# One block for a graph layer and the attention behind it: no meeting of the engines between, the flag made and loaded sooner, the last peaks ahead of the last norm's transposes

## The chip, the cores and the metric

The kernel runs on one core of one Trainium2 chip. The metric is the device time of one execution in microseconds (us), as the median over runs. Engines are named as in the profile: PE is TensorE (PEld its weight loads), DVE VectorE, ACT ScalarE, POOL GpSimd, SP SyncE. A name with q behind it (PEldq, SPq) stands for that engine's own sequencer, which works off waits, register instructions, branches and DMA issues.

## The reference, cut to what matters

There are 16 graphs of 512 nodes with 128 features. Two layers follow one another: a graph layer with two rounds of masked softmax, a layer norm and a feed-forward part, and then a relational attention with its own feed-forward part. The adjacency matrix `adj` holds the relation between two nodes.

```python
x = _L0_gnn_ref(x, adj, W1, a1, W2, a2, ...)      # graph layer, 16 graphs
q = (src @ Wq + bq).reshape(Bb, Nn, h, dh)...      # attention on its result
k = (src @ Wk + bk).reshape(Bb, Nn, h, dh)...
attn = jax.nn.softmax(jnp.einsum('bhid,bhjd->bhij', q, k) / np.sqrt(dh), axis=-1)
for r in range(Wv.shape[0]):                       # 4 relations
    mask = (adj_matrix == r)[:, None]
    out = out + jnp.einsum('bhij,bhjd->bhid', attn * mask, v_r)
x = _ln(src + out @ Wo + bo, g1, beta1)
return _ln(x + gelu(x @ W1 + b1) @ W2 + b2, g2, beta2)
```

With the inputs of this case each entry of `adj` is 0 or 1. The kernel is written for all four relations, and finds out on the chip whether any other code than these two occurs. It keeps the answer as a flag, `general` (one integer in SBUF). The attention stands in the program twice: path 1 for a set flag, path 0 for only zeros and ones.

## The kernel before, in words

Every engine has a program of its own, written out by hand with semaphores. `build` calls `graph_layer`, which opens a block, writes the programs of all five engines into it and closes it. Then it opens a second block for `attention`. At the end of a block each engine drains and all five meet, and the next block's first instructions come behind that meeting. Its instructions are recorded on line 365.

**The graph layer** is a software pipeline over the 16 graphs. Its loop (L457) ends at 318 us, and its last steps are written out in functions called `tail`. In these tails the first work of the attention is done already (the class `FirstQueries`): queries and keys of graphs 0 and 1, their split into three bf16 parts, which go through a scratch tensor in HBM into stacks with 96 rows, and the first 24 "peaks". A peak is one matmul of query rows against keys (`first_qk.peak`, L305, 128x512) whose row maximum DVE takes (`first_qk.most`, L311). PE writes the peaks in turn into three banks, `pair`, `row` and `turn`, so peak n waits until maximum n-3 is taken (semaphore `peak_read`).

At the end of PE's tail stand in this order: peaks 18 and 19, a transpose of `other` (the column in which DVE gathered whether a row saw another code, L685), `turn_n(B - 1)` (four transposes of the last graph's normed rows, L519, which wait for ACT's `centre`, L821), peaks 20 to 23. ACT's tail ends with `rstds`, `centre` and `keep_x` (L839 to L846, L821, L807), which write the last graph's result into `xs`. DVE's tail ends with maxima 16 and 17, the statistics of the last norm, maxima 18 and 19, `norm_shift` (L927), the two small instructions that make the flag (L1016 and L1018), and maxima 20 to 23. At the tail's begin stands on DVE `norm_shift(B - 2)` ahead of maximum 0, and on PE peaks 0 to 2, `turn_h`, peaks 3 and 4, `turn_n(B - 2)` and `feed_up(B - 1, 0)` (L567).

**The attention** begins on each engine with `both_paths` (L1199): a wait for `flagged`, a load of the flag from SBUF into a register (L1200, TENSOR_LOAD and two register instructions behind it), and a branch on it (L1201). Path 1 comes first in each program and path 0 behind it, so these inputs jump over all of path 1. SP loads a row of ones ahead of `both_paths` and behind the branch the stacks of graph 1 (L1215). POOL clears some pads ahead of it (L1746 to L1749). Each graph then takes one turn of eight steps. In a step PE computes four peaks of six steps later (L1260) and four heads' scores (L1275) and weighs values (L1302), ACT takes exponentials (L1422), and POOL and DVE multiply by the mask (L1765, L1591). Turns 0, 1, 14 and 15 are written out, the others run in a loop of two turns (L1168).

Many buffers of the attention lie where the graph layer's tiles lay, in SBUF and in PSUM; the meeting is what keeps them apart.

Of the kernel before, what the change touches and what calls it, by code (L numbers as in the profile page):

```python
# [9 lines left out]
ALU = mybir.AluOpType  # L10
ACT = mybir.ActivationFunctionType
AX = mybir.AxisListType

P = 128
# [344 lines left out]
def graph_layer(nc, z, w, io, xs, codes, other, general, flagged, shared, first_qk, sem_b, keep):  # L359
# [5 lines left out]
    with ExitStack() as ctx:  # L365
# [82 lines left out]
        block = ctx.enter_context(nc.Block())  # L448
# [23 lines left out]
        def _(sp):  # L472
# [15 lines left out]
            first_qk.move(sp)  # L488

        @block.tensor  # L490
        def _(pe):
# [136 lines left out]
            def peaks(start, stop):  # L628
                for n in range(start, stop):
                    first_qk.peak(pe, peak_banks, n)  # L630

            def tail():
# [37 lines left out]
                peaks(0, 3)  # L670

                turn_h(B - 1)
                peaks(3, 5)
                turn_n(B - 2)
# [9 lines left out]
                pe.wait_ge(other_made, 1)  # L684
                pe.transpose(pair[0:1, 1, 0:P], other[:, :], ident[:, :]).then_inc(other_turned, 1)  # L685
                turn_n(B - 1)
                peaks(20, 24)
# [5 lines left out]
        def _(act):  # L693
# [42 lines left out]
            def tail():  # L736
# [48 lines left out]
                first_qk.mask(act, 1)  # L785
                rstds(1, B - 1)
# [65 lines left out]
        def _(dve):  # L852
# [124 lines left out]
            def tail():  # L977
# [28 lines left out]
                norm_shift(B - 2)  # L1006

# [7 lines left out]
                dve.wait_ge(other_turned, 1)  # L1015
                dve.tensor_reduce(widest[:, :], pair[0:1, 1, 0:P], AX.X, ALU.max).then_inc(flag_step, 1)  # L1016
                dve.wait_ge(flag_step, 1)
                dve.tensor_scalar(general[:, :], widest[:, :], 0.5, None, ALU.is_gt).then_inc(flagged, 1)  # L1018
                most(20, 24)
# [25 lines left out]
        def _(pool):  # L1045
# [20 lines left out]
            for b in range(2):  # L1066
                scale_hw(B - 2 + b)
                for n in range(2):
                    first_qk.third_part(pool, b, n)


def attention(nc, block, z, w, xs, codes, general, flagged, scratch, first_qk, sem, shared, out, keep):
# [13 lines left out]
    with ExitStack() as ctx:  # L1086
# [111 lines left out]
        def both_paths(eng, run):  # L1198
            eng.wait_ge(flagged, 1)  # L1199
            flag = eng.value_load(general[0:1, 0:1], min_val=0, max_val=1)  # L1200
            with eng.If(flag):  # L1201
                run(1, [float(r) for r in range(1, R)] + [None])
            with eng.Else():
                run(0, [1.0])

        @block.sync
        def _(sp):
            def run(path, rels):
# [29 lines left out]
                for n in range(2):  # L1238
                    sp.wait_ge(sem(f"parts_out{n}"), 48 * B)
            load_ones(sp, w, k_stack[1]).then_inc(sem("ones_in1"), 16)  # L1240
            both_paths(sp, run)
# [3 lines left out]
        def _(pe):  # L1245
            ident, ident_b = w["ident"], w["ident_b"]
            def run(path, rels):
# [58 lines left out]
                def item(t, name, by):  # L1306
# [4 lines left out]
                    past(pe, sem("misc_read"), reads_before(path, t, name))  # L1311
                    if name in ("q", "k"):
# [64 lines left out]
            both_paths(pe, run)  # L1377
# [32 lines left out]
        def _(act):  # L1410
# [129 lines left out]
            both_paths(act, run)  # L1540
# [24 lines left out]
        def _(dve):  # L1565
# [129 lines left out]
            both_paths(dve, run)  # L1695
# [49 lines left out]
        def _(pool):  # L1745
            pool.memset(val[1][:, :, :, DH + 1:32], 0.0)  # L1746
# [33 lines left out]
            both_paths(pool, run)  # L1780
# [164 lines left out]
def build(nc, io, out):  # L1945

    z = Sizes(io["x"], io["L0_gnn_w_ff1"].shape[1], io["L1_gnn_Wv"].shape[0])
    with ExitStack() as keep:
# [32 lines left out]
        first_qk = FirstQueries(z, w, xs, codes, scratch, shared, sem, sb)  # L1981
        w["wff1"], w["wff2"] = [None, sb("wff1_1", [P, z.F])], [None, sb("wff2_1", [P, z.FC, z.D])]
        with ExitStack() as first:
            w["wcat"] = sb("wcat", [P, z.D + 4], till=first)
            w["wff1"][0], w["wff2"][0] = sb("wff1_0", [P, z.F], till=first), sb("wff2_0", [P, z.FC, z.D], till=first)
            graph_layer(nc, z, w, io, xs, codes, other, general, flagged, shared, first_qk, sem, keep)
        with nc.Block() as block:
            attention(nc, block, z, w, xs, codes, general, flagged, scratch, first_qk, sem, shared, out, keep)
# [17 lines left out]
```

## Time and profile before

| | |
|---|---|
| median of 3 runs | 1168.77 us (1168.24 to 1168.93) |
| the profiled execution | 1167.32 us |
| its span, first to last instruction | 1165.5 us |
| PE busy | 1067.7 us (92%) |
| DVE busy | 940.0 us (81%) |
| ACT busy | 734.0 us (63%) |
| POOL busy | 602.8 us (52%) |
| mean granted clock of TensorE | 0.983 |
| end of the graph layer's last DVE instruction | 404.50 us |
| first PE instruction of the attention | 409.61 us |

The span counts from the first to the last instruction of the one profiled execution; 1.8 us of the execution lie around it. Starts in the rows are us from the span's start. A matmul's start and end are modelled, and busy time of PE is not the same as PE at its peak. A clock of 1.00 is 2.4 GHz, and 0.50 is 1.2 GHz.

### The profile page before, as it was taken

The numbers are of one execution on the slowest core, as the hardware profiler recorded it, in microseconds if no ns is written. First come the engines' busy times: TensorE is split into PE (matmuls) and PEld (weight loads), VectorE is DVE, ScalarE is ACT, GpSimd is POOL, SyncE is SP. The second block draws the span as 40 slices with busy tenths as digits, with TensorE's granted clock in tenths as the row PEclk, the third lists the DMA queues.
The fourth block names the chain that finished last, engine by engine and source line by source line (L and its number), as shares of the span: only waits on it lengthen the run. The fifth ranks groups of instructions, "written<-read, shape, count | busy, mean of one in ns | idle before, by whom it ended". The sixth has DMA issues, their size and how long they took to land.

```text
span 1165.5 us, 21832 instructions
## 1 busy us (share of the span) xinstructions
PE 1067.7 (92%) x6087; PEld 513.7 (44%) x6087; DVE 940.0 (81%) x2342; ACT 734.0 (63%) x1339; POOL 602.8 (52%) x506
## 2 busy tenths in 40 slices
PE   4699999999998689999999999999999999999995
PEld 3566766766755223333333333333333333244442
DVE  2888888888897778888978888889788888748777
ACT  3477787787785455656665666566656665654442
POOL 3332322322302068788878887888788877700000
PEclk9799999999999889999999999999999999999998
DMA  4321131131105033314331433143314320000000
GB/s 150 128 101 63 54 108 54 54 108 54 54 24 150 3 114 105 94 45 119 102 88 45 117 104 91 40 117 104 92 40 117 104 78 2 1 10 28 36 36 36
DMA packets 49547, 86.55 MB, mean 74 GB/s; under 512 B 8919, under 2 KB 35927, under 8 KB 44378
## 3 DMA queue, kind: packets, MB, share of 16 engines
q1 hardware_dynamic: 46586, 85.59, 23.9%
q10 hardware_dynamic: 2912, 0.40, 0.2%
q8 instruction: 20, 0.33, 0.1%
q14 instruction: 29, 0.24, 0.1%
HBM read 52.12 MB, written 29.36 MB: 70 GB/s over the span
## 4 chain that ended last, share of the span: by engine, by line
PE 52%; DVE 5%; POOL 3%; issue 3%; ACT 2%; ACTq 0%; POOLq 0%; DVEq 0%
PE b_o_ps L1302 18%; PE b_peak L1260 9%; PE b_score L1275 7%; PE b_peak L1852 4%; PE b_score L1844 3%; POOL b_picked L1765 3%; PE b_misc L1323 2%; PE b_misc L1313 2%; DVE top L1577 1%; PE b_misc L1338 1%; PE b_peak L1844 1%; PE b_misc L1322 1%; PE b_misc L1333 1%; ACT b_o_t L1433 1%; PE b_score L1837 1%
## 5 line engine op out<-in xcount | busy, mean ns | idle before, releaser
L1577 DVE TENSOR_REDUCE top<-b_peak 128x1 f32<-128x512 f32 x488 | 320.2, 684 | 75.3 <-PE b_peak L1260 73.8
L1422 ACT ACTIVATE b_prob<-b_score 128x1024 f32<-128x1024 f32 x256 | 257.8, 1025 | 156.9 <-PE b_score L1275 111.5
L1765 POOL TENSOR_TENSOR b_picked<-b_prob,mask 128x512 f32<-128x512 f32 x192 | 233.9, 1238 | 61.7 <-ACT b_prob L1422 48.5
L1765 POOL TENSOR_TENSOR b_picked<-b_prob,b_mask 128x512 f32<-128x512 f32 x185 | 226.2, 1243 | 55.7 <-ACT b_prob L1422 45.3
L467 POOL TENSOR_SCALAR a_code<-a_adj_in 128x512 bf16<-128x512 int32 x64 | 72.2, 1129 | 95.1 <-DVE a_xw_n L896 66.1
L1062 POOL TENSOR_TENSOR a_hw_n<-a_hw,a_inv 128x512 f32<-128x512 f32 x16 | 23.3, 1456 | 175.8 <-DVE a_inv L889 168.7
L833 ACT ACTIVATE a_att<-a_att,a_least 128x512 f32<-128x512 f32 x128 | 91.8, 720 | 31.3 <-DVE a_least L862 31.3
L1260 PE MATMUL b_peak<-b_k_stack,b_q_stack 96*128 96x512 bf16 x256 | 98.4, 384 | 6.9 <-DVE top L1577 6.5
L1260 PE MATMUL b_peak<-shared 96*128 96x512 bf16 x232 | 90.3, 390 | 10.2 <-issue 6.2
L862 DVE CUSTOM_DVE_ANT_0 a_att<-a_att,a_no_edge 128x512 f32<-128x512 f32 x128 | 88.7, 710 | 2.7 <-issue 2.2
L583 PE MATMUL a_turn<-a_hw_n,a_att 128*128 128x128 f32 x512 | 62.4, 281 | 17.6 <-POOL a_hw_n L1062 17.6
L1275 PE MATMUL b_score<-shared 98*128 98x512 bf16 x256 | 77.8, 385 | 0.0
L1275 PE MATMUL b_score<-b_q_stack,b_k_stack 98*128 98x512 bf16 x256 | 76.2, 379 | 0.0
L583 PEld LDWEIGHTS a_turn<-a_hw_n,a_att 128*128 128x128 f32 x512 | 59.8, 196 | 29.9 <-issue 29.9
L1302 PE MATMUL b_o_ps<-b_picked,b_dval 128*32 128x512 f32 x512 | 68.2, 604 | 1.6 <-DVE b_picked L1591 1.6
L1260 PEld LDWEIGHTS b_peak<-b_k_stack,b_q_stack 96*128 96x128 bf16 x256 | 24.6, 96 | 102.2 <-DVE top L1577 61.8
L1882 ACT ACTIVATE shared<-b_score,bff 128x512 f32<-128x512 f32 x48 | 33.0, 687 | 56.6 <-PE b_score L1844 56.5
L1302 PE MATMUL b_o_ps<-b_prob,b_val 128*32 128x512 f32 x512 | 67.1, 595 | 1.5 <-ACT b_o_t L1433 0.5
L1302 PE MATMUL b_o_ps<-b_picked,dval 128*32 128x512 f32 x512 | 68.2, 605 | 0.0
L1302 PE MATMUL b_o_ps<-b_prob,val 128*32 128x512 f32 x512 | 67.0, 595 | 1.0 <-ACT b_o_t L1433 0.3
L567 PE MATMUL a_mid<-a_h_t,wff 128*128 128x512 f32 x128 | 64.2, 606 | 3.1 <-ACT a_h_t L794 3.1
L1260 PEld LDWEIGHTS b_peak<-shared 96*128 96x128 bf16 x232 | 22.5, 97 | 95.6 <-DVE top L1577 59.5
(240 smaller groups left out, 2033.1 us busy)
## 6 DMA issues: line engine op xcount, KB each, us to landing
a_adj_in<-in_adj SPq DMA_DIRECT2D x16, 1024.0 KB, 5.3
scratch<-shared SPq DMA_DIRECT2D x32, 384.0 KB, 2.7
shared<-scratch SPq DMA_DIRECT2D x16, 768.0 KB, 6.5
scratch<-shared SPq DMA_DIRECT2D x32, 256.0 KB, 2.1
b_q_stack<-scratch SPq DMA_DIRECT2D x8, 768.0 KB, 5.5
b_k_stack<-scratch SPq DMA_DIRECT2D x8, 768.0 KB, 8.2
a_x_in<-in_x SPq DMA_DIRECT2D x16, 256.0 KB, 2.7
xs<-in_x SPq DMA_DIRECT2D x16, 256.0 KB, 5.4
```

Of the source, the lines that this page charges most:

```text
L467: eng.tensor_scalar(code[:, c, :].rearrange("p (k q) -> p k q", k=C), adj_in[:, c, :].rearrange("p (q k) -> p k q", k=C), CODE_HI, CODE_LO ...
L567: pe.matmul(mid[f % 2][:, :], w["wff1"][0][:, f * P:(f + 1) * P], h_t[:, :], start=True, stop=True).then_inc(mid_done, 1)
L583: mm = pe.matmul(turn[:, ic * D:(ic + 1) * D], att[1][:, jc, ic * P:(ic + 1) * P], hw_n[:, jc, :], start=(jc == 0), stop=(jc == C - 1))
L833: act.activation(att[k][:, c, :], att[k][:, c, :], ACT.Exp, bias=least[k][:, c:c + 1], scale=-1.0, accum_out=total[k][:, c:c + 1]).then_in ...
L862: dve.tensor_tensor_reduce(att[k][:, c, :], att[k][:, c, :], no_edge[:, c, :], 1.0, HIGHEST, ALU.add, ALU.min, least[k][:, c:c + 1]).then_ ...
L1260: pe.matmul(peak[hh % 2][:, :], q_stack[par][0:K, h, c * P:(c + 1) * P], k_stack[par][0:K, h, :], start=True, stop=True).then_inc(sem("pea ...
L1275: mm = pe.matmul(score[u][:, k, :], k_stack[par][:, h, c * P:(c + 1) * P], q_stack[par][:, h, :], start=True, stop=True)
L1302: mm = pe.matmul(o_ps[32 * hh:32 * hh + 32, :], v[:, c, GH * g + hh, :], src[:, hh, :], start=(c == 0 and rel is None), stop=(c == C - 1 a ...
L1422: act.activation(prob[s % 2][:, 2 * u:2 * u + 2, :], score[u][:, :, :], ACT.Exp, scale=float(DH) ** -0.5).then_inc(sem("exp_ready"), 1)
L1577: dve.tensor_reduce(top[g][:, hh, c:c + 1], peak[hh % 2][:, :], AX.X, ALU.max, negate=True).then_inc(sem("peak_read"), 1)
L1765: pool.tensor_tensor(picked[(NR * s + rel) % 2][:, hh, :], prob[s % 2][:, hh, :], m, ALU.mult).then_inc(sem("picked_pool"), 1)
L1844: pe.matmul(self.mid[f], self.w["wff1"][1][:, f * P:(f + 1) * P], self.x_t[par][:, :], start=True, stop=True).then_inc(self.mid_done[f], 1)
```

## The change

Both layers stand in one block. Each engine goes from the end of its tail straight into its part of the attention. In place of the meeting each engine but DVE waits for `peak_read` to reach 24, and SP and POOL also for the last graph in `xs` (`x_kept`); PE waits for that ahead of its first query product in the first turn only. The flag's transpose moves on PE from behind peak 19 to behind peak 2, into another bank (`mid[1]`), and its two instructions on DVE from behind maximum 19 to ahead of maximum 0; `turn_n(B - 2)`, which writes that bank next, waits for `flagged`. Every engine loads the flag into its register inside its tail (`load_flag`). On PE, peaks 20 to 23 move ahead of `turn_n(B - 1)`. The line numbers in the diff are those of before.

```diff
@@ -356,7 +356,7 @@
-def graph_layer(nc, z, w, io, xs, codes, other, general, flagged, shared, first_qk, sem_b, keep):
+def graph_layer(nc, block, z, w, io, xs, codes, other, general, flagged, shared, first_qk, sem_b, keep):
@@ -445,7 +445,11 @@
-        block = ctx.enter_context(nc.Block())
+        flags = {}
+
+        def load_flag(eng, name):
+            eng.wait_ge(flagged, 1)
+            flags[name] = eng.value_load(general[0:1, 0:1], min_val=0, max_val=1)
@@ -486,6 +490,7 @@
             first_qk.move(sp)
+            load_flag(sp, "sync")
@@ -668,9 +673,12 @@
                 peaks(0, 3)
+                pe.wait_ge(other_made, 1)
+                pe.transpose(mid[1][0:1, 0:P], other[:, :], ident[:, :]).then_inc(other_turned, 1)
 
                 turn_h(B - 1)
                 peaks(3, 5)
+                pe.wait_ge(flagged, 1)
                 turn_n(B - 2)
@@ -681,10 +689,9 @@
                 turn_y(B - 1)
                 peaks(18, 20)
-                pe.wait_ge(other_made, 1)
-                pe.transpose(pair[0:1, 1, 0:P], other[:, :], ident[:, :]).then_inc(other_turned, 1)
+                load_flag(pe, "tensor")
+                peaks(20, 24)
                 turn_n(B - 1)
-                peaks(20, 24)
@@ -783,6 +790,7 @@
                 first_qk.mask(act, 1)
+                load_flag(act, "scalar")
                 rstds(1, B - 1)
@@ -1004,6 +1012,10 @@
                 norm_shift(B - 2)
+                dve.wait_ge(other_turned, 1)
+                dve.tensor_reduce(widest[:, :], mid[1][0:1, 0:P], AX.X, ALU.max).then_inc(flag_step, 1)
+                dve.wait_ge(flag_step, 1)
+                dve.tensor_scalar(general[:, :], widest[:, :], 0.5, None, ALU.is_gt).then_inc(flagged, 1)
 
                 most(0, 16)
@@ -1012,11 +1024,9 @@
                 most(18, 20)
                 norm_shift(B - 1)
-                dve.wait_ge(other_turned, 1)
-                dve.tensor_reduce(widest[:, :], pair[0:1, 1, 0:P], AX.X, ALU.max).then_inc(flag_step, 1)
-                dve.wait_ge(flag_step, 1)
-                dve.tensor_scalar(general[:, :], widest[:, :], 0.5, None, ALU.is_gt).then_inc(flagged, 1)
-                most(20, 24)
+                most(20, 22)
+                load_flag(dve, "vector")
+                most(22, 24)
@@ -1067,9 +1077,11 @@
                     first_qk.third_part(pool, b, n)
+            load_flag(pool, "gpsimd")
+        return flags, x_kept
@@ -1195,10 +1207,16 @@
-        def both_paths(eng, run):
-            eng.wait_ge(flagged, 1)
-            flag = eng.value_load(general[0:1, 0:1], min_val=0, max_val=1)
-            with eng.If(flag):
+        def peaks_read(eng):
+            eng.wait_ge(sem("peak_read"), FirstQueries.PEAKS)
+
+        def rows_kept(eng):
+            eng.wait_ge(x_kept, B)
+
+        def both_paths(eng, name, run):
+            with eng.If(flags[name]):
                 run(1, [float(r) for r in range(1, R)] + [None])
             with eng.Else():
                 run(0, [1.0])
@@ -1237,8 +1255,10 @@
+            peaks_read(sp)
+            rows_kept(sp)
             load_ones(sp, w, k_stack[1]).then_inc(sem("ones_in1"), 16)
-            both_paths(sp, run)
+            both_paths(sp, "sync", run)
@@ -1309,6 +1329,8 @@
                     past(pe, sem("misc_read"), reads_before(path, t, name))
+                    if isinstance(t, int) and t == 0 and name == "q":
+                        rows_kept(pe)
@@ -1374,7 +1396,8 @@
-            both_paths(pe, run)
+            peaks_read(pe)
+            both_paths(pe, "tensor", run)
@@ -1537,7 +1560,8 @@
-            both_paths(act, run)
+            peaks_read(act)
+            both_paths(act, "scalar", run)
@@ -1743,6 +1767,8 @@
         def _(pool):
+            peaks_read(pool)
+            rows_kept(pool)
             pool.memset(val[1][:, :, :, DH + 1:32], 0.0)
@@ -1979,13 +2005,13 @@
+        block = keep.enter_context(nc.Block())
...
-            graph_layer(nc, z, w, io, xs, codes, other, general, flagged, shared, first_qk, sem, keep)
-        with nc.Block() as block:
-            attention(nc, block, z, w, xs, codes, general, flagged, scratch, first_qk, sem, shared, out, keep)
+            flags, x_kept = graph_layer(nc, block, z, w, io, xs, codes, other, general, flagged, shared, first_qk, sem, keep)
+        attention(nc, block, z, w, xs, codes, flags, x_kept, scratch, first_qk, sem, shared, out, keep)
```

## Rows read from the trace of the kernel before

**Rows 1.** Windows: stretch, length, busy us (x instructions) of each engine, PEclk, DMA

```profile
399.20:404.50 5.30, 2.93 (x8) 1.25 (x8) 2.50 (x5) 1.97 (x5) 0.00 (x0) 0.50 0.00 0
404.50:409.60 5.10, 0.00 (x0) 0.00 (x0) 0.00 (x1) 0.00 (x0) 1.95 (x5) 0.50 0.24 53
409.60:416.20 6.60, 6.58 (x14) 2.30 (x14) 3.12 (x5) 2.73 (x3) 3.38 (x3) 0.50 0.83 230
416.20:422.80 6.60, 5.28 (x34) 1.32 (x34) 6.60 (x9) 5.36 (x6) 5.47 (x5) 1.00 0.35 123
```

**Rows 2.** Chain that ended last, 394 to 412 us: start, us, what

```profile
404.79 4.83 issue
```

**Rows 3.** Line 365, the block's end: one row of its instructions

```profile
L365 PEldq EVENT_SEMAPHORE  x1: 51/51/51, 404.7 to 404.7; - x1
```

**Rows 4.** Lines 1200 and 1201, sequencer instructions: count, ns min/median/max, starts

```profile
L1200 PEldq TENSOR_LOAD <-general x1: 483/483/483, 404.9 to 404.9; - x1
L1200 DVEq TENSOR_LOAD <-general x1: 548/548/548, 404.8 to 404.8; - x1
L1200 SPq TENSOR_LOAD <-general x1: 913/913/913, 405.5 to 405.5; - x1
...
L1201 PEldq COMPARE_BRANCH  x1: 3817/3817/3817, 405.7 to 405.7; - x1
L1201 DVEq COMPARE_BRANCH  x1: 56/56/56, 405.7 to 405.7; - x1
```

**Rows 5.** Timeline, 397 to 404 us: start, us, engine, line, operation, [idle before]

```profile
397.53 0.66 DVE L311 TENSOR_REDUCE top<-a_pair 128x1 f32<-128x512 f32 x1
397.65 0.30 ACT L839 ACTIVATE a_lnv<-a_mv,eps 128x4 f32<-128x4 f32 x1 [0.93 <-DVE a_mv L913]
...
398.70 0.15 DVE L927 SCALAR_TENSOR_TENSOR a_shift<-a_mv,a_rstd 128x4 f32<-128x4 f32 x1
398.77 0.27 DVE L1016 TENSOR_REDUCE a_widest<-a_pair 1x1 f32<-1x128 f32 x1
398.89 1.50 ACT L821 ACTIVATE a_y<-a_mid,a_shift,a_rstd 128x128 f32<-128x128 f32 x4 [0.71 <-DVE a_shift L927]
399.08 0.14 DVE L1018 TENSOR_SCALAR general<-a_widest 1x1 int32<-1x1 f32 x1
400.44 1.11 PE L519 MATMUL a_mid<-ident,a_y 128*128 128x128 f32 x4 [4.19 <-ACT a_y L821]
...
401.60 0.78 ACT L807 ACTIVATE xs<-a_mid,columns 128x512 f32<-128x512 f32 x1 [1.21 <-PE a_mid L519]
...
402.02 0.69 DVE L311 TENSOR_REDUCE top<-a_turn 128x1 f32<-128x512 f32 x1 [2.80 <-PE a_turn L305]
...
403.82 0.68 DVE L311 TENSOR_REDUCE top<-a_turn 128x1 f32<-128x512 f32 x1
```

**Rows 6.** Timeline, 381 to 386 us

```profile
381.65 0.16 DVE L927 SCALAR_TENSOR_TENSOR a_shift<-a_mv,a_rstd 128x4 f32<-128x4 f32 x1
381.72 0.69 DVE L311 TENSOR_REDUCE top<-a_pair 128x1 f32<-128x512 f32 x1
...
383.06 0.39 PE L305 MATMUL a_row<-shared 96*128 96x512 bf16 x1 [0.21 <-DVE top L311]
...
383.40 0.66 PE L519 MATMUL a_mid<-ident,a_y 128*128 128x128 f32 x4
...
385.45 0.69 DVE L311 TENSOR_REDUCE top<-a_turn 128x1 f32<-128x512 f32 x1 [0.65 <-PE a_turn L305]
```

**Rows 7.** Line 1168, the attention's loop: PE's branch at its end

```profile
L1168 PEldq COMPARE_BRANCH  x6: 76/208/219, 562.7 to 950.6; - x6
```

**Rows 8.** Timeline, 407 to 420 us

```profile
407.91 1.23 SPq L1215 DMA_DIRECT2D b_k_stack<-scratch  x1
...
412.22 3.38 POOL L1765 TENSOR_TENSOR b_picked<-b_prob,mask 128x512 f32<-128x512 f32 x3 [5.47 <-ACT b_prob L1422]
...
419.78 0.38 PE L1260 MATMUL b_peak<-b_k_stack,b_q_stack 96*128 96x512 bf16 x1 [1.32 <-DVE top L1577]
```

**Rows 9.** DMA issues, 404 to 420 us: KB each, median us from issue to landing

```profile
b_k_stack<-scratch SPq DMA_DIRECT2D x1, 768.0 KB, 10.1
```

More of the change, by code:

```diff
@@ L1069, in _, with attention @@
                     first_qk.third_part(pool, b, n)
-def attention(nc, block, z, w, xs, codes, general, flagged, scratch, first_qk, sem, shared, out, keep):
+            load_flag(pool, "gpsimd")
+        return flags, x_kept
+def attention(nc, block, z, w, xs, codes, flags, x_kept, scratch, first_qk, sem, shared, out, keep):
     with ExitStack() as ctx:
@@ L1694, in run @@
                 turns(dve, turn, last)
-            both_paths(dve, run)
+            both_paths(dve, "vector", run)
             ff.take(dve, 1)
@@ L1779, in run @@
                 turns(pool, turn)
-            both_paths(pool, run)
+            both_paths(pool, "gpsimd", run)
 class FeedForward:
```

## The prediction

> **What bounds the kernel now.** Over the whole span PE is busy most, but the change touches no loop, so its worth is read where the two layers meet. I read the windows there first, then the chain of waits, then the sequencer instructions of the block's end and of the branch, then the timeline ahead of the meeting. The windows [rows 1] show a hole: between 404.50 and 409.60 us only POOL does anything, and TensorE's granted clock is 0.50 (1.2 GHz) from before it until 416.20. The chain [rows 2] calls 404.79 to 409.62 "issue": no engine waits for another's data, the instruction streams themselves are late. The sequencer rows say with what. PE's semaphore of the meeting comes at 404.7 [rows 3], its load of the flag at 404.9 takes 0.48 us, two register instructions follow, and its branch starts at 405.7 and takes 3.82 us [rows 4]. It ends at 409.5 and PE's first matmul follows at once. DVE's branch at 405.7 is recorded with 0.06 us [rows 4], but nothing of DVE is needed before PE's first peak, so what DVE waits for behind its branch is not to be seen.
>
> Ahead of the meeting, DVE's last maximum ends at 403.82 + 0.68 = 404.50 [rows 5]. It is late because DVE sat idle for 2.80 us ahead of maximum 20 at 402.02, and PE 4.19 us ahead of `turn_n(B - 1)` at 400.44, which waited for ACT's centring from 398.89 [rows 5]. Peaks 20 to 23 stand behind that transpose though they need nothing of it. So the section is bound first by an order, then by the meeting and the load, then by PE's branch.
>
> **The change, part by part.**
>
> *Peaks ahead of the transposes.* DVE ends maximum 19 and `norm_shift` and began the flag at 398.77 [rows 5]. The banks of peaks 20 to 22 are free when maxima 17 to 19 are taken, so PE can write each before DVE comes to it, at half clock too. Maximum 20 then starts at 398.77, and three more follow at the spacing of those in the trace, (403.82 - 402.02) / 3 = 0.60 us: the 24th ends at 398.77 + 3 x 0.60 + 0.68 = 401.25, which is 3.25 us sooner. `turn_n(B - 1)` needs the centred rows at 400.4, later than PE has peak 23 behind it (its bank is free with maximum 20, at about 399.5), so it hardly moves.
>
> *Flag made ahead of maximum 0.* The two DVE instructions leave a place where they cost nothing (DVE went idle behind them) and enter one where they cost 0.45 us (398.77 to 399.08 + 0.14) [rows 5]. Maximum 0 moves from 381.72 to 382.17, and PE's peak 4 from 383.06 to 383.5 [rows 6]. Behind it stands `turn_n(B - 2)`, at 383.40 before, now about 0.2 us behind peak 4: 383.7, 0.3 us late. What comes behind it on PE, `feed_up` and peak 5, is late by the same 0.3. DVE's own 0.45 is covered by its idle 0.65 us ahead of maximum 5 at 385.45 [rows 6], PE's 0.3 is not. I charge 0.3 us; the bounds are 0 and 0.45. The transpose on PE goes into idle time, and the new wait for `flagged`, with `turn_n(B - 2)` and all of PE queued behind it, ends at 382.2, before peak 4.
>
> *The register loads.* SP's and POOL's are done while those engines wait. ACT's falls beside a mask copy and 0.93 us of idle time ahead of L839 [rows 5]. PE's comes behind peak 19, where PE is idle. DVE's stands between maxima 21 and 22. It took 0.55 us plus two register instructions, 0.9 in all (404.8 to its branch at 405.7) [rows 4]. I take 0, as it is the sequencer that does it while maxima 20 and 21 run for 1.2 us; if the sequencer comes to it only when they are done, it costs 0.9. Bounds 0 and 0.9.
>
> *No meeting.* Before, 404.50 to 405.7 passed from the last maximum to PE's branch. Now PE waits for that maximum's semaphore and branches, about 0.1 us. Saved: 1.1 us.
>
> *The branch itself stays.* It still comes after the last wait, as the stream of path 0 is only chosen there, so 3.8 us are paid as before. Nothing shortens it but less traffic from the other engines' branches, which no longer fall within the same 0.2 us; I take no gain, and bound it by 0 and 1.0.
>
> *Who else could be late.* The last graph is in `xs` at 401.60 + 0.78 + 0.3 = 402.7 [rows 5]. POOL's pads then take 1.95 us [rows 1], to 404.7, and its first multiplication, at 412.22 after 5.47 us of idle time [rows 8], is needed at 408.2. SP's ones and its stack loads wait for 402.7 too; the second load was issued at 407.91 [rows 8], now near 404.0, and with 10.1 us to landing [rows 9] it is there at 414.1. PE wants it where it stood at 419.78 [rows 8], now 415.7. That is 1.6 us of cover, against 1.8 before. Where POOL's cover goes, the first weighing is late by the excess; where SP's goes, peak 0 of graph 1 is.
>
> *The clock.* It stays at 0.50 for 6.6 us after PE restarts, and in these PE is busy for 6.58 [rows 1]. PE's hole shrinks from 5.1 to some 4 us, so I assume that it falls and comes back after as long: 0. If it never fell, or came back at once, up to 3.3 us more would be saved (half of 6.58). If it came back 3 us later, up to 1.5 more would be lost.
>
> **The sum.** 3.25 - 0.3 + 1.1 = 4.05 us. The profiled execution took 1167.32 us (span 1165.5 and 1.8 around it), which gives 1163.3. That execution stands 1.45 us below the median of the runs, so against 1168.77 it is 1164.7. Everything in the attention follows relative to PE's start, so I expect the saving to last to the end. About 0.2%, 2.3 us, is what a measurement of this kernel can tell from no change.
>
> **What the notes say of the branch.** PE's branch that closes the attention's loop takes 0.21 us [rows 7], the one over path 1 3.82. The Trainium skill, page "Runtime: NRT & Kernel Launch", section on instruction fetch mechanics, says that a taken branch whose target lies outside the loaded window of the stream must wait for a fetch. By that rule, the trace agrees: one branch is long, the others are short. It speaks against hoping for the whole hole of 5.1 us.
>
> **The rivals.**
>
> *Slower: a loop loses its short branch.* The change adds and removes a few instructions on each engine ahead of the attention's loop, so its body lies elsewhere in the stream. If one of PE's turns back now cost what the jump over path 1 costs, it would be 3.82 - 0.21 = 3.6 us each time, and five of the loop's six branches are taken (the last takes 0.076 us) [rows 7]: 18.0 - 4.05, 1182.8 us. It decides as soon as two turns back are long. For it: the branch over path 1 has that price. Against: the shift is a handful of instructions, and no loop branch of this trace is long. Chance 0.04. The Trainium skill's rule named above would make the same of a loop whose head has left the window.
>
> *No change: a second long branch.* Each engine now has two bodies in one block. If PE went from the first to the second with a jump of its own that costs as the other does, 3.6 us would come back: 1168.3. Nothing in the trace shows such a jump where one body follows another. Chance 0.05.
>
> *No change: the gain is spent.* DVE's load stands in line (0.9) and the clock comes back some 3 us later (1.5): 4.05 - 2.4 = 1.65, 1167.1. For it: PE's work of 399 to 401 us is now spread thinner; against it: DVE's sequencer ran ahead elsewhere. Chance 0.10.
>
> *More: the clock comes back sooner.* PE has less idle time on both sides of the hole, and half of the 3.3 us would be gained, 1.7: 1163.0. Chance 0.20.
>
> **How the numbers follow.** The forecast, 1164.7, has the remaining 0.61. It and the rival of the clock make faster by over 0.2% 0.81; the two that spend the gain make 0.14 within 0.2%, with a little of the forecast's own spread going either way; slower has 0.05. The range reaches down to the sooner clock, 1163.0, less the 0.3 of the flag, 1162.7, and up to 1167.2, the spent gain. Outside lie the second jump, the loop and the far end of the clock's bound, under 0.2 in all.
>
> **What would show each step.** In the changed profile the 24th maximum should end at 401.5 to 401.6, with no idle time ahead of maximum 20, and none over 0.1 us ahead of maximum 22, where DVE's load would show. Maximum 5 should stand near 385.75. PE's branch should start near 401.6 and take 3.8 us, and its first peak of the attention should start near 405.5. The clock should be 0.50 before that and for 6 to 7 us behind it. No loop branch of PE should be above 0.3 us. I am wrong if PE's branch starts later than 402.6, if it starts in time but the time is not 3 us shorter, or if POOL or a stack load is what PE waits for in the first turn.

## The result, and the profile after

The changed kernel takes 1164.61 us (median of 18 runs), the kernel before 1169.38 us (median of 18 that ran beside it). The ratio is 0.9958 with a 95% interval of 0.9948 to 0.9969, so 3.6 to 6.1 us are saved. A second set of runs (c0 below) gave 0.9963, 0.995 to 0.9976. The profiled execution took 1164.80 us, with a span of 1163.0.

PE's branch in the profile after (count, ns min/median/max, starts):

```profile
L1219 PEldq COMPARE_BRANCH  x1: 3359/3359/3359, 404.2 to 404.2; - x1
```

The timeline of the same execution, maximum 5 first, then DVE's last `norm_shift`, maxima 20 and 23 (the 24th), and PE's first peak of the attention:

```profile
388.38 0.69 DVE L311 TENSOR_REDUCE top<-a_turn 128x1 f32<-128x512 f32 x1 [1.84 <-PE a_turn L305]
...
401.63 0.15 DVE L935 SCALAR_TENSOR_TENSOR a_shift<-a_mv,a_rstd 128x4 f32<-128x4 f32 x1
...
401.70 0.69 DVE L311 TENSOR_REDUCE top<-a_turn 128x1 f32<-128x512 f32 x1
...
403.49 0.68 DVE L311 TENSOR_REDUCE top<-a_turn 128x1 f32<-128x512 f32 x1
...
407.63 0.61 PE L1280 MATMUL b_peak<-shared 96*128 96x512 bf16 x1 [3.14 <-issue]
```

The two executions reach this place at different times (`norm_shift(B - 1)` at 401.63 against 398.70), so all is counted from there. Maximum 20 follows at once, where it came after 3.3 us [rows 5]. The 24th maximum ends at 404.17, that is 2.54 us behind `norm_shift` instead of 5.80. PE's branch starts 0.04 us behind that end instead of 1.2 [rows 3, 4]. The first peak comes 6.00 us behind `norm_shift`, where it was 10.92. From the 24th maximum to the first peak PE now does nothing but branch.

The windows around it (stretch, length, busy us of each engine, PEclk, DMA):

```profile
401.80:407.60 5.80, 2.30 (x6) 0.89 (x6) 2.37 (x4) 2.28 (x5) 1.95 (x5) 0.50 0.05 13
407.60:412.00 4.40, 4.37 (x10) 1.82 (x11) 2.67 (x4) 2.05 (x2) 1.77 (x2) 0.50 0.95 233
412.00:420.00 8.00, 6.67 (x40) 1.74 (x39) 6.46 (x9) 6.04 (x7) 7.27 (x7) 1.00 0.66 187
```

The clock still falls, but it is at 1.2 GHz for 4.4 us behind PE's restart, not for 6.6 [rows 1]. In c0, the second profile of this kernel, it is 4.5 us.

### The profile page after: what moved, and what is told of

Same layout as the page of the kernel before. It is cut to its first block and busy times, and to the rows that moved or that the text cites. A ratio compares the mean times of both kernels' runs of the same rounds, so it can differ in the third digit from the quotient of the medians.

```text
span 1163.0 us, 21824 instructions
## 1 busy us (share of the span) xinstructions
PE 1071.9 (92%) x6087; PEld 517.9 (45%) x6087; DVE 939.1 (81%) x2342; ACT 734.0 (63%) x1339; POOL 602.9 (52%) x506
## 3 DMA queue, kind: packets, MB, share of 16 engines
q1 hardware_dynamic: 46586, 85.59, 23.9%
## 5 line engine op out<-in xcount | busy, mean ns | idle before, releaser
L588 PE MATMUL a_turn<-a_hw_n,a_att 128*128 128x128 f32 x512 | 65.5, 290 | 17.6 <-POOL a_hw_n L1072 17.6
L588 PEld LDWEIGHTS a_turn<-a_hw_n,a_att 128*128 128x128 f32 x512 | 63.0, 204 | 29.9 <-issue 29.9
```

Of the source, the lines that this page charges most:

```text
L588: mm = pe.matmul(turn[:, ic * D:(ic + 1) * D], att[1][:, jc, ic * P:(ic + 1) * P], hw_n[:, jc, :], start=(jc == 0), stop=(jc == C - 1))
```

## The experiments

Eleven variants ran, and the changed kernel once more, each beside the kernel before. The table counts from DVE's last `norm_shift` in each profile: start and duration of PE's branch on the flag, the first peak of the attention, and the third peak of graph 1, the last a mark behind the ramp (419.78 [rows 8] is the first of these peaks). The ratio is to the kernel before.

| kernel | branch starts | takes | first peak | graph 1, 3rd peak | ratio (95%) |
|---|---|---|---|---|---|
| before | 7.0 | 3.82 | 10.9 | 23.9 | 1 |
| changed | 2.6 | 3.36 | 6.0 | 18.0 | 0.9958 (0.9948 to 0.9969) |
| c0, changed again | 2.6 | 3.54 | 6.2 | 18.2 | 0.9963 (0.995 to 0.9976) |
| a1, peaks late | 6.0 | 3.86 | 9.9 | 21.7 | 0.9987 (0.9973 to 1.0) |
| a2, flag late | 2.9 | 3.36 | 6.4 | 18.3 | 0.995 (0.9933 to 0.9968) |
| a3, block only | 6.0 | 3.57 | 9.6 | 21.7 | 0.9987 (0.9974 to 1.0) |
| a4, before, peaks early | 4.9 | 3.38 | 8.3 | 20.9 | 0.9983 (0.9969 to 0.9997) |
| b1, paths swapped | 2.6 | 0.07 | 2.7 | 18.3 | 0.997 (0.9957 to 0.9982) |
| b2, branch in the tail | -2.2 | 3.68 | 4.7 | 19.0 | 0.9961 (0.9946 to 0.9975) |
| b3, branch hint | 2.6 | 3.92 | 6.6 | 18.4 | 0.9948 (0.993 to 0.9966) |
| b4, PE kept busy | 2.6 | 4.29 | 6.9 | 18.4 | 0.9962 (0.9946 to 0.9977) |
| c1, stack early | 2.6 | 3.66 | 6.3 | 18.2 | 0.9952 (0.9934 to 0.9971) |
| d1, layout | 2.6 | 0.07 | 2.7 | 18.3 | 0.9967 (0.995 to 0.9983) |
| d2, layout, stack early | 2.6 | 0.07 | 2.7 | 14.7 | 0.994 (0.9922 to 0.9958) |

A ratio's interval is some 1.2 to 2.1 us to each side, so steps of 1 us are read from the traces and the ratio only says whether they last.

### The three parts apart

**a1.** The order of peaks 20 to 23 is undone.

```diff
                 load_flag(pe, "tensor")
-                peaks(20, 24)
                 turn_n(B - 1)
+                peaks(20, 24)
```

> The changed kernel with peaks 20 to 23 behind the last transposes again, as before. Theory (the order of the peaks is most of the gain): DVE idles some 2.8 us ahead of maximum 20 again, and from the last norm_shift to PE's first peak of the attention it is 9.0 to 9.4 us, where the changed kernel has 6.0 and the kernel before 10.9. The time is 2.9 to 3.3 us over the changed kernel's, 0.998 to 0.999 of before. Rival (the removed meeting and the branch behind it carry the gain): at most 1 us is lost, ratio to before 0.996 to 0.997.

The timeline of a1 shows DVE idle ahead of maximum 20, as before:

```profile
403.50 0.69 DVE L311 TENSOR_REDUCE top<-a_turn 128x1 f32<-128x512 f32 x1 [3.17 <-PE a_turn L305]
```

The 24th maximum ends 3.4 us later than in the changed kernel and the first peak comes at 9.9, a little over the theory's 9.4, as the branch took 3.86. Ratio 0.9987 against 0.9958, 3.4 us: near the theory's 3, not the rival's 1.

**a2.** The flag is made behind maximum 19 and loaded last by PE and ACT.

```diff
                 peaks(18, 20)
-                load_flag(pe, "tensor")
+                pe.wait_ge(other_made, 1)
+                pe.transpose(pair[0:1, 1, 0:P], other[:, :], ident[:, :]).then_inc(other_turned, 1)
                 peaks(20, 24)
                 turn_n(B - 1)
+                load_flag(pe, "tensor")
...
                 norm_shift(B - 2)
-                dve.wait_ge(other_turned, 1)
-                dve.tensor_reduce(widest[:, :], mid[1][0:1, 0:P], AX.X, ALU.max).then_inc(flag_step, 1)
-                dve.wait_ge(flag_step, 1)
-                dve.tensor_scalar(general[:, :], widest[:, :], 0.5, None, ALU.is_gt).then_inc(flagged, 1)
...
                 norm_shift(B - 1)
+                dve.wait_ge(other_turned, 1)
+                dve.tensor_reduce(widest[:, :], pair[0:1, 1, 0:P], AX.X, ALU.max).then_inc(flag_step, 1)
+                dve.wait_ge(flag_step, 1)
+                dve.tensor_scalar(general[:, :], widest[:, :], 0.5, None, ALU.is_gt).then_inc(flagged, 1)
                 most(20, 22)
```

> The changed kernel with the flag made behind maximum 19 as before and loaded behind that (PE and ACT load it last in their tails). Theory (making it early costs 0.3 us plus a dip of the clock that is there in one run and not in another): from norm_shift(B - 2) to the start of maximum 5 it is 3.8 us as before against 5.35 in the changed kernel's profile; the two flag instructions put 0.45 us between maximum 19 and 20; the time is the changed kernel's within 1 us either way, ratio to before 0.995 to 0.997. Rival (the clock dip of 1.2 us belongs to the early flag): ratio below 0.995.

From `norm_shift(B - 2)` to maximum 5 it is 3.80 us, as expected. The ratio is within the noise of the changed kernel's, and it stands on the rival's bound of 0.995 and so does not decide alone. What decides are c0 and a1, which have the early flag and 3.80 us too (below): the dip does not belong to the early flag, and the theory's 0.3 us for it are not there. On the other side the late flag costs 0.37 us: with the peaks early, maximum 20 is ready behind `norm_shift`, and the flag's two instructions stand ahead of it. The 24th maximum ends 2.91 us behind `norm_shift` instead of 2.54, and the first peak comes at 6.4 instead of 6.0, with the same 3.36 us of branch.

**a3.** Only the one block: a1's and a2's edits together, so PE's tail ends

```diff
-                load_flag(pe, "tensor")
-                peaks(20, 24)
                 turn_n(B - 1)
+                peaks(20, 24)
+                load_flag(pe, "tensor")
```

> Only the one block: flag late and peaks late as before, no meeting, flag loaded in the tails. Theory: from DVE's 24th maximum to PE's branch 0.05 us instead of 1.2, and PE's branch 3.4 instead of 3.8 us as the engines no longer branch together; 1.2 to 1.7 us less than before, ratio 0.9985 to 0.999. Rival (the hole of 5.1 us goes with the meeting): ratio 0.996 or less. Second rival (the branch gets its 3.8 us back): 1.1 us.

PE's branch starts 0.04 us behind the 24th maximum, takes 3.57 us, and the ratio is 0.9987. The hole did not go with the meeting.

**a4.** The kernel before, with the peaks early.

```diff
-                turn_n(B - 1)
                 peaks(20, 24)
+                turn_n(B - 1)
```

> The kernel before, two blocks and flag late, with peaks 20 to 23 ahead of the last transposes. Theory (terms do not simply add: the meeting now waits for ACT's last copy instead of DVE): the 24th maximum ends 3.0 us sooner against norm_shift, but PE's first peak of the attention comes only 1.9 to 2.2 us sooner, ratio to before about 0.998. Rival (terms add): 2.8 us or more, ratio 0.9975 or less.

ACT's last copy in its timeline, and PE's semaphore of the meeting:

```profile
406.60 0.78 ACT L807 ACTIVATE xs<-a_mid,columns 128x512 f32<-128x512 f32 x1 [1.21 <-PE a_mid L519]
```

```profile
L365 PEldq EVENT_SEMAPHORE  x1: 51/51/51, 407.6 to 407.6; - x1
```

DVE has the 24th maximum at 406.61, ACT its copy at 407.4, and the meeting ends at 407.6. So the meeting eats 0.8 us of what the order of the peaks gives. The first peak comes 2.6 us sooner than before, of which 0.44 is a shorter branch (3.38 us). Without that it is 2.1, as the theory has it. a3 alone gives 1.3 us to the first peak, a4 alone 2.6, and both together with the late flag, which is a2, 4.5. With each kernel's own branch time taken out these are 1.0, 2.1 and 4.1: together the parts give 0.9 us more than alone, which is near the 0.8 us that PE no longer waits for ACT's last copy.

### What the branch's time is

**b1.** The flag is inverted, and path 0 stands directly behind the branch; path 1 is jumped over at path 0's end.

```diff
-                dve.tensor_scalar(general[:, :], widest[:, :], 0.5, None, ALU.is_gt).then_inc(flagged, 1)
+                dve.tensor_scalar(general[:, :], widest[:, :], 0.5, None, ALU.is_le).then_inc(flagged, 1)
...
             with eng.If(flags[name]):
-                run(1, [float(r) for r in range(1, R)] + [None])
-            with eng.Else():
                 run(0, [1.0])
+            with eng.Else():
+                run(1, [float(r) for r in range(1, R)] + [None])
```

> The changed kernel with the flag inverted and path 0 written first, so that it follows the branch directly and path 1 is jumped over at its end, near 1020 us. Theory (the branch's 3.4 us are the fetch of instructions far away): PE's branch on the flag takes 0.3 us or less and its first peak comes 3.0 to 3.4 us sooner after the last norm_shift (about 2.7 instead of 6.0); then the first turn may wait for graph 1's stack. The jump at path 0's end costs PE 3.3 to 3.8 us instead of 0.18. The time is the changed kernel's within 1.5 us. Rival (the branch on a register is what is slow): the branch still takes over 3 us, the jump at the end stays short.

```profile
L1219 PEldq COMPARE_BRANCH  x2: 73/1868/3663, 404.9 to 1023.2; - x2
```

The row holds two branches of PE: 73 ns at 404.9, on the flag, and 3663 ns at 1023.2, over path 1. The long time moved with the distance, not with the register; nor is it that a branch is taken, as the loop's taken branches are short [rows 7]. This is what the Trainium skill says in the page "Runtime: NRT & Kernel Launch", section on instruction fetch mechanics: a taken branch out of the loaded window waits for a fetch. The trace agrees, with 3.66 against 0.07 us.

The profile also has the fetch itself, as transfers of kind "instruction". These are the rows of queue 8 in the stretch of PE's branch (packets, MB, share of the time of 16 DMA engines): the changed kernel (404.21 to 407.57 us), the kernel before (405.74 to 409.56), and b4 (402.35 to 406.64).

```profile
q8 instruction: 1, 0.02, 1.9%
q8 instruction: 1, 0.02, 2.4%
q8 instruction: 1, 0.02, 2.6%
```

It is one transfer of 16 KB each time, of 1.01, 1.45 and 1.75 us by the trace's own records. Such a transfer starts 0.9 to 1.4 us behind the start of every far branch of PE, and between 402 and 406 us of b1, where the branch falls through, there is none. The branch's time less that of its transfer is 2.3 to 2.5 us in thirteen of the fourteen far branches of PE, and 2.7 in b2. So the branch is a fetch, and it varies with how long its transfer takes.

And yet the ratio is 0.997, no better than the changed kernel's. The timeline of PE in b1:

```profile
405.07 0.60 PE L1280 MATMUL b_peak<-shared 96*128 96x512 bf16 x1
...
416.18 0.59 PE L1280 MATMUL b_peak<-b_k_stack,b_q_stack 96*128 96x512 bf16 x1 [2.97 <-DMA b_k_stack<-scratch]
```

PE starts 3.3 us sooner and then waits 2.97 us for graph 1's stack, whose load SP still issues only when the last norm is in `xs`. In the changed kernel this load was just in time. The wait costs twice: d2 below, which does not have it, is 1.9 us ahead at this peak, and 1.6 us more at the third, because in b1 the clock falls again behind the wait and is at 1.2 GHz for 3.4 us. The long jump at 1023 us comes on top.

**b2.** PE's branch goes ahead of peaks 21 to 23, which with the last transposes stand at the head of both paths.

```diff
                 load_flag(pe, "tensor")
-                peaks(20, 24)
-                turn_n(B - 1)
+                peaks(20, 21)
...
-            peaks_read(pe)
-            both_paths(pe, "tensor", run)
+            def rest_and_run(path, rels):
+                last_peaks(pe)
+                peaks_read(pe)
+                run(path, rels)
+            both_paths(pe, "tensor", rest_and_run)
```

> The changed kernel with PE's branch ahead of peaks 21 to 23 and of the last transposes, which stand at the head of both paths. Theory (the branch costs what no other work covers): PE's branch still takes 3.4 to 3.9 us but runs while ACT centres; the 24th maximum ends about 1.2 us later against norm_shift than in the changed kernel, PE's first peak of the attention follows it within 0.2 us and so comes 4.0 to 4.7 us after norm_shift instead of 6.0. Ratio to before 0.993 to 0.9955. Rival (graph 1's stack, loaded no sooner, then holds PE): the first peak is as early, but the third peak of graph 1 is not over 0.5 us earlier than in the changed kernel, ratio 0.9955 to 0.9965.

The branch takes 3.68 us while ACT is not yet done, and PE's first peak comes at 4.7 us. The 24th maximum ends 2.1 us later against `norm_shift` than in the changed kernel, where the theory had 1.2. And the third peak of graph 1 is at 19.0, later than in the changed kernel; neither theory had the reason. Its rows of DVE's branch and first maximum, and the window from PE's first peak on (busy us of each engine, PEclk, DMA):

```profile
L1229 DVEq COMPARE_BRANCH  x1: 56/56/56, 406.8 to 406.8; - x1
```

```profile
409.82 2.09 DVE L1614 TENSOR_REDUCE top<-b_peak 128x1 f32<-128x512 f32 x3 [2.38 <-PE b_peak L1290]
```

```profile
407.50:416.60 9.10, 7.92 (x18) 2.38 (x22) 4.29 (x7) 3.86 (x5) 5.36 (x9) 0.50 0.76 193
```

PE's first peak, started at 407.50, is done at 408.11; DVE takes it 1.7 us later, 3.0 us behind its own branch at 406.8. So a branch recorded with 0.06 us holds DVE's next instruction as well, and the engine that the row names (PE) had long been done. ACT's first exponential too starts only 2.8 us behind its branch, 1.3 us after its scores are done. In this stretch four instruction transfers of 8 KB go through queue 14, the first 1.2 us behind DVE's branch. In d2, where DVE's branch falls through, DVE takes the first peak 0.04 us after its end. In the other kernels with a far branch DVE branched no later than PE, and PE's stall covered it. PE then waits for DVE, and the clock stays at 1.2 GHz for over 9 us behind the first peak, where the changed kernel has 4.4. How much of the 2.4 us that this ramp is longer belongs to the late DVE and how much to the clock is not separated.

**b3.** A prefetch hint for PE's branch behind its load of the flag; path 0 is the taken side.

```diff
                 load_flag(pe, "tensor")
+                flags["hint"] = pe.mark_branch_hint_location()
                 peaks(20, 24)
...
-            both_paths(pe, "tensor", run)
+            pe.br_eq(flags["tensor"], 0, on_true="pe_path0", on_false="pe_path1").branch_hint(flags["hint"])
```

> The changed kernel with a prefetch hint for PE's branch, given behind its load of the flag; the branch is written so that path 0 is its taken side, all else is as it was. Theory (fetch): the branch takes under 0.5 us, PE's first peak comes 3 us sooner, then POOL, ACT or the stack of graph 1 (landing 9 to 10 us behind its issue) become what the first turn waits for, so 1 to 3 us of the 3 remain: ratio to before 0.993 to 0.995. Rival (the 3.4 us are not a fetch): nothing changes, 0.9955 to 0.9965.

```profile
L693 PEldq BRANCH_PREFETCH_HINT  x1: 55/55/55, 399.6 to 399.6; - x1
```

```profile
L1401 PEldq COMPARE_BRANCH  x1: 3916/3916/3916, 404.3 to 404.3; - x1
```

The hint ran 4.7 us ahead of the branch and did nothing for it: 3.92 us. Taken alone this would speak for the rival, but b1 excludes that. Between the hint and the branch there is no transfer on queue 8; it starts 1.0 us behind the branch's start, as without a hint. So the hint fetched nothing; why stays open.

**b4.** 21 extra matmuls on PE between peak 20 and the branch, the last 10 behind the transposes; their results are used by nothing.

```diff
+                def fill(count):
+                    for _ in range(count):
+                        pe.matmul(out[:, :], first_qk.q_stack0[0:96, 0, 0:P], first_qk.k_stack0[0:96, 0, :], start=True, stop=True)
...
-                peaks(20, 24)
+                peaks(20, 21)
+                fill(5)
+                peaks(21, 22)
+                fill(2)
+                peaks(22, 23)
+                fill(2)
+                peaks(23, 24)
+                fill(2)
                 turn_n(B - 1)
+                fill(10)
```

> The changed kernel with 21 extra matmuls (96x512 bf16, result unused) on PE between peak 20 and the branch, 10 of them behind the last transposes so that they run while the branch is fetched. Nothing else reads or waits for them. Theory (the half clock behind the hole costs up to 1 us, not 3): the granted clock stays at 1.00 or falls later, and from PE's first peak to its third peak of graph 1 it is 11 to 11.9 us instead of 11.97; the time is the changed kernel's within 1 us. Rival (the clock is what limits the first turn): that stretch falls by 1.5 us or more.

```profile
406.60:410.40 3.80, 3.70 (x9) 1.64 (x10) 2.28 (x4) 1.75 (x2) 1.33 (x2) 0.55 1.06 291
```

The extra matmuls did not keep the half clock away, they only shortened it: the clock is at 2.4 GHz up to 406.6, falls at 407.0, 0.3 us behind the first peak, and is at 1.2 GHz for 3.4 us, where the changed kernel has 4.4 and the kernel before 6.6. From the first peak to the third of graph 1 it is 11.5, 12.0 and 13.0 us in these three. So each microsecond at the half clock costs a little under half a microsecond of this ramp, and the 4.4 us of the changed kernel about 2 us, an estimate (4.4 x 0.46) that goes on below 3.4 us, where there is no run. The rival's 1.5 us could not have come, as most of the half clock was still there: b4 does not decide between the two. The branch took 4.29 us here, the longest of all, with the longest transfer, and ate the gain; whether the matmuls in PE's queue lengthen it was not tried.

### The changed kernel again, and two more edits, alone and together

**c0.** The changed kernel, unchanged.

> The changed kernel once more, for comparison on the same chip: ratio to before 0.9948 to 0.9969, and from the last norm_shift to PE's first peak of the attention 6.0 to 6.6 us, as its branch takes 3.4 to 3.9. If the dip of the clock at 385 us belongs to the early flag it is here again (maximum 5 at 5.3 us behind norm_shift(B - 2)); if it does not, it can be missing (3.8).

```profile
384.47 0.15 DVE L935 SCALAR_TENSOR_TENSOR a_shift<-a_mv,a_rstd 128x4 f32<-128x4 f32 x1
...
386.91 1.11 PE L572 MATMUL a_mid<-a_h_t,wff 128*128 128x512 f32 x2
...
388.27 0.69 DVE L311 TENSOR_REDUCE top<-a_turn 128x1 f32<-128x512 f32 x1 [0.29 <-PE a_turn L305]
```

388.27 - 384.47 = 3.80 us, as before, and DVE's idle time ahead of maximum 5 is 0.29 instead of 0.65 us [rows 6]: the flag's two instructions are wholly covered. The 1.84 us in the changed kernel's own profile are no cost of the flag. There the clock was at 1.2 GHz from 384.7 to 388.1 us, and PE's matmuls took nearly twice as long. That dip is in five of the fourteen profiles, a4 with its late flag among them, and missing in c0, a1, b3, b4, c1 and d2, which have the early flag.

**c1.** SP loads graph 1's key stack and ones once the parts are stored (383.6 us), the query stack once the last feed-forward sum is made (396.1 us), and not in the first turn any more.

```diff
-                        load_stacks(b + 1, (par + 1) % 2)
+                        if not (isinstance(b, int) and b == 0):
+                            load_stacks(b + 1, (par + 1) % 2)
...
+            for n in (1, 0):
+                sp.wait_ge(sem(f"parts_out{n}"), 96)
+                if n == 0:
+                    sp.wait_ge(layer_summed[1], B)
+                sp.dma_start((q_stack, k_stack)[n][1][0:K, :, :], stack_rows(scratch[1, n])).then_inc(sem("stacked"), 16)
+                if n == 1:
+                    load_ones(sp, w, k_stack[1]).then_inc(sem("ones_in1"), 16)
             peaks_read(sp)
             rows_kept(sp)
-            load_ones(sp, w, k_stack[1]).then_inc(sem("ones_in1"), 16)
```

> The changed kernel with SP loading graph 1's key stack and ones as soon as the parts are stored, and its query stack as soon as the graph layer's last feed-forward sum is made, ahead of the last norm. Theory (with the branch in place the stack is only just in time, so it costs nothing there): PE's first peak at 6.0 to 6.5 us behind norm_shift, its third peak of graph 1 at most 0.4 us sooner, ratio to before 0.9945 to 0.9965, the changed kernel's. Rival (the stack already holds the first turn in the changed kernel): 0.8 us or more sooner behind the first peak.

11.9 us from the first peak to the third of graph 1, against 12.0: as expected, the stack costs nothing while the branch hides it.

**d1.** b1's order of the paths, and on PE, ACT and DVE the whole rest of the program inside each path, so that the jump over path 1 comes last of all. Beside b1's edit, on PE, and likewise on ACT and DVE:

```diff
-            both_paths(pe, "tensor", run)
+            def to_end():
+                ff.turn_x(pe, 1)
+                ff.second(pe, 0)
...
+            def to_the_end(path, rels):
+                run(path, rels)
+                to_end()
+            both_paths(pe, "tensor", to_the_end)
```

> The changed kernel with path 0 written first and each path of PE, ACT and DVE carrying the rest of the program to its end, so that zeros and ones never jump far before the end. Theory: PE's branch 0.1 us, no jump near 1020 us, first peak 2.7 us behind norm_shift, but the wait for graph 1's stack (about 3 us) takes the gain back: from norm_shift to the third peak of graph 1 17.5 to 18.5 us, as in the changed kernel, ratio to before 0.9945 to 0.9965. Rival (the stack matters little): 15 us, ratio 0.993.

As the theory had it: first peak at 2.7, third peak of graph 1 at 18.3. PE's long jump now stands at 1156 us, behind PE's last matmul, where nobody waits for it.

**d2.** d1 and c1 together.

> Both: the layout without far jumps and graph 1's stack loaded early. Theory: PE's branch 0.1 us, first peak 2.7 us behind norm_shift, no wait for the stack, from norm_shift to the third peak of graph 1 14.5 to 15.5 us against 18.0 in the changed kernel, ratio to before 0.992 to 0.9945, faster than both kernels. Rival (POOL's pads and the half clock take over): 16.5 us or more, ratio above 0.9945.

```profile
409.76 0.38 PE L1287 MATMUL b_peak<-b_k_stack,b_q_stack 96*128 96x512 bf16 x1 [0.98 <-DVE top L1620]
```

The first peak comes at 2.7 us, the third of graph 1 at 14.7, 3.3 us sooner than in the changed kernel, and at graph 1's first peak PE waits for a maximum, not for a DMA. The median is 1161.50 us, ratio 0.994 (0.9922 to 0.9958), clearly faster than the kernel before. Against the changed kernel of the same set, 1165.41 us and 0.9963, the intervals overlap a little, and the medians' 3.9 us are not proof by themselves: c1's median is 2.9 us under c0's too, though its trace gains 0.1 us. The evidence is the trace's 3.3 us, where each of the two edits alone gains no more than 0.1 us.

## Why the prediction was right, and where its terms were off

The time forecast, 1164.7 us, and its sign and size were borne out (1164.61 measured). That the two agree to 0.1 us is luck. The kernel before came out 0.6 us slower in the 18 runs than in the three that the forecast started from, and the saving is 4.8 us instead of 4.05, as three terms were too careful: the flag, the branch and the clock.

The forecast's signs were given as times from the span's start, and one of them, PE's branch no later than 402.6, was not kept: it starts at 404.2. But the profiled execution reached the last `norm_shift` 2.9 us later than the one before, and counted from there the bound is 3.9 us and the branch starts at 2.6.

*Peaks ahead of the transposes, 3.25 us.* Right: the 24th maximum ends 3.26 us sooner behind `norm_shift` (2.54 against 5.80), and a1 gives it back.

*Flag made early, 0.3 us.* Wrong: it costs 0 (3.80 us in c0, a1, c1 and others). The step that failed is the chain that I built behind peak 4. It had the transposes 0.3 us late, and they start 0.25 us late (2.00 us behind `norm_shift(B - 2)` in c0, 1.75 before), and it took `feed_up` to be as late. But `feed_up` waits for ACT's `h_t`, in the kernel before already:

```profile
384.07 0.30 PEld L567 LDWEIGHTS a_mid<-a_h_t,wff 128*128 128x128 f32 x2 [0.25 <-ACT a_h_t L794]
```

It starts 2.42 us behind `norm_shift(B - 2)` there and 2.44 in c0, so PE's peak 5 is not late.

*No meeting, 1.1 us.* Right: 1.2 by the rows. That the meeting would have held up the earlier peaks for ACT's sake was not in the prediction; a4 shows 0.8 us of it.

*The branch stays.* Right, also in its cause, which b1 shows. But its size was put at 3.8 us, and it is 3.36 here and 3.54 in c0, a gain of 0.3 to 0.5 us for which the sum has 0. It varies from 3.36 to 3.92 us over the ten profiles whose branch on the flag is a far one, b4's 4.29 aside, and follows the time of its transfer. I had put a possible gain down to less traffic of the other engines' branches. That was not borne out: in a4 ACT, POOL, DVE and PE branch within 0.2 us and PE's takes 3.38, in a1 all but DVE with 3.86. Why the same 16 KB take 1.0 us in one execution and 1.5 in another is open.

*DVE's load, 0 of 0 to 0.9.* Right: it starts at 401.6, beside `norm_shift` and maximum 20, and maximum 22 is not late.

*SP's and POOL's cover.* PE waits for neither in the changed kernel, as forecast. But SP's cover was sized at 1.6 us and is 0.5: the stack's second load is issued at 407.23 and lands 9.1 us later, at 416.3, and PE takes it at 416.8. PE came sooner than forecast, by the shorter branch and the sooner clock. b1 and d1 show how thin it is: PE starts 3.3 us sooner, and the wait for the stack and the clock that falls behind it take all of that.

*The clock, 0.* Off: it came back 4.4 us behind PE's restart instead of 6.6, and the ramp to the third peak of graph 1 is 1.0 us shorter. That was the rival with 0.20, and it came true in part beside the forecast, with 1.0 of its 1.7 us. With it the saving at that mark is 23.9 - 18.0 = 5.9 us, more than the 4.05 of the sum; the ratio's interval (3.6 to 6.1 us) holds both, so how much of the last 2 us reaches the end is not settled. At the first peak, ahead of the ramp, the parts add up: 3.26 for the peaks' order, 1.2 for the meeting and 0.46 for the branch are the 4.9 us between 10.9 and 6.0. The profiled executions alone would mislead: they differ by 2.5 us, as the one after lost 1.4 us ahead of the change's first line and 1.5 us in the dip at 385.

The slower rival, loops losing their short branches, did not occur: no branch of PE's loops is long in any of these profiles. Nor is there a second long jump between the two bodies.

## What to carry to other kernels

An engine's idle hole at a seam may be made of parts in series: here an order of work, a meeting, and an instruction fetch. Take each away alone and look at what ends the wait next, since one part's gain can be held by another part (the meeting, by ACT's copy) or by a transfer that was only just in time (the stack), and a wait can bring the clock down and cost once more behind it. Count from an event that both executions have, not from the span's start. If a branch is always taken one way, write that way directly behind it, and put the jump over the other where nobody waits; here this paid only together with the earlier stack (d2).

## What the runs showed of the hardware that was not expected

A far branch of PE takes the time of one 16 KB instruction transfer (1.0 to 1.8 us) and 2.3 to 2.7 us more, and the profile shows that transfer. A far branch holds DVE too, though the profile gives it a long duration on PE only: DVE's was recorded with 0.06 us, and its next instruction came 3.0 us later (b2, one profile). A branch prefetch hint given 4.7 us ahead started no transfer and did not shorten PE's branch (3.92 us). And the clock was at 1.2 GHz for 3.4 us near 385 us in five of fourteen profiles, at the same place of the program, which costs 1.2 to 1.6 us from `norm_shift(B - 2)` to maximum 5 and is one part of why single executions of one kernel differ by over 6 us.
